# Tokenizer: query chain by halves, keys two whole pairs ahead, pooling spread, token sum on TensorE

**Trace summary.** How to read it: one execution, slowest core, us unless ns; L and a number is a source line. 1 busy time by engine, 2 the same in 40 slices (tenths; PEclk the granted TensorE clock), 3 DMA queues, 4 the chain that set the end, 5 groups by cost and what they waited for, 6 DMA issues and landing times. The chain is left out here.

```text
span 2486.7 us, 39176 instructions
## 1 busy us (share of the span) xinstructions
PE 2024.7 (81%) x12588; PEld 944.7 (38%) x12604; DVE 1736.4 (70%) x3816; ACT 1360.5 (55%) x2426; POOL 604.3 (24%) x631
## 2 busy tenths in 40 slices
PE   6777777877777788887777678777779999999997
PEld 2222222222223565655444445555522222223232
DVE  2777678777688555555799765675667877777776
ACT  4444444444443577776677656656535555555553
POOL 5666667767675000000000001101100000000000
PEclk9988899899899789989899979989779999999999
DMA  4656565666655100000000100000000000000000
GB/s 186 185 170 186 175 183 175 186 191 186 194 164 141 25 1 0 0 0 0 1 0 0 26 1 1 0 0 0 1 0 5 5 8 4 8 8 4 8 5 13
DMA packets 72599, 152.20 MB, mean 61 GB/s; under 512 B 25168, under 2 KB 27216, under 8 KB 64080
## 3 DMA queue, kind: packets, MB, share of 16 engines
q1 hardware_dynamic: 72528, 151.30, 20.5%
HBM read 138.69 MB, written 12.58 MB: 61 GB/s over the span
## 5 line engine op out<-in xcount | busy, mean ns | idle before, releaser
L1860 DVE SCALAR_TENSOR_TENSOR mo_hid<-psum,mo_nb,mo_gbs 128x1024 f32<-128x1024 f32 x256 | 328.2, 1282 | 138.9 <-ACT mo_gbs L1729 98.2
L1729 ACT ACTIVATE mo_gbs<-psum 128x1024 f32<-128x1024 f32 x256 | 261.0, 1020 | 226.7 <-PE psum L1632 226.7
L254 PE MATMUL psum<-tok_x,tok_wkc 64*64 64x256 f32 x2048 | 303.8, 421 | 19.5 <-DVE tok_zp L623 18.8
L609 DVE TENSOR_TENSOR tok_kq<-psum,tok_qs 128x512 f32<-128x512 f32 x256 | 175.7, 686 | 194.6 <-PE psum L254 194.2
L254 PE MATMUL psum<-tok_x,tok_wvc 64*64 64x256 f32 x2048 | 303.4, 421 | 5.6 <-DVE tok_zp L623 5.6
L1647 PE MATMUL psum<-mo_hid,mo_w2c 128*64 128x512 f32 x1024 | 276.6, 618 | 7.5 <-DVE mo_hid L1860 5.3
L1641 PE MATMUL psum<-mo_hs,mo_stage 64*128 64x512 f32 x1024 | 264.1, 594 | 0.3 <-DVE mo_dsel L1915 0.3
L1381 POOL TENSOR_TENSOR ho_mr<-ho_vps,ho_tab 128x256 f32<-128x256 f32 x32 | 23.2, 726 | 927.0 <-ACT ho_vps L1330 926.9
L364 POOL TENSOR_TENSOR tok_zh<-tok_zp 128x256 f32<-128x256 f32 x256 | 194.2, 760 | 222.4 <-DVE tok_zp L623 222.4
L254 PEld LDWEIGHTS psum<-tok_x,tok_wkc 64*64 64x64 f32 x2048 | 134.8, 143 | 242.5 <-issue 209.0
L623 DVE TENSOR_TENSOR tok_zp<-psum,tok_wide 128x512 f32<-128x512 f32 x256 | 174.1, 680 | 2.6 <-DMA tok_wide<-tok_shared 2.4
(11 more groups left out here) (295 smaller groups left out, 4284.6 us busy)
## 6 DMA issues: line engine op xcount, KB each, us to landing
tok_x<-x SPq DMA_DIRECT2D x64, 1024.0 KB, 5.2
tok_wide<-tok_shared SPq DMA_DIRECT2D x256, 256.0 KB, 4.8
tok_shared<-tok_share SPq DMA_DIRECT2D x32, 256.0 KB, 2.0
out<-mo_yb SPq DMA_DIRECT2D x64, 64.0 KB, 1.6
weights_sb<-weights_in SPq DMA_DIRECT2D x1, 1789.0 KB, 8.7
consts_sb<-consts SPq DMA_DIRECT2D x1, 1042.0 KB, 4.9
mo_stage<-experts_up SPq DMA_DIRECT2D x2, 512.0 KB, 6.4
mo_wdown<-experts_down SPq DMA_DIRECT2D x1, 512.0 KB, 8.9
```

The source lines that it names most:

```text
L254: return nc.tensor.matmul(out, lhsT, rhs, start=start, stop=stop, **kw)
L609: V.tensor_tensor(patches(kq[:, c * CH:(c + 1) * CH]), patches(ps[:, KEY[c % 2], :]), over_pixels(qs[:, at:at + CP], CP), ALU.mult).then_i ...
L1729: A(images(gbs[e % 2]), ps[:, GB:GB + 2, :], ACT.Copy).then_inc(S["gbs"], 1)
L1860: V.scalar_tensor_tensor(images(hid[e % 2]), ps[:, at:at + 2, :], nb1[:, e:e + 1], images(gbs[e % 2]), ALU.max, ALU.mult)\
```

**Old kernel.**

| | before |
|---|---|
| time, median of 3 | 2478.46 us |
| the profiled execution's own time | 2488.81 us |
| its span, granted clock | 2486.7 us, 0.919 |
| busy in the span: TensorE, VectorE, ScalarE, GpSimd | 81%, 70%, 55%, 24% |
| GpSimd's work ends (tokenizer over) | between 700 and 820 us |
| one pair, from the scaled copy of one query to that of the next | 23.9 us |

**Reference program.**

```python
x = features.reshape(b, c, h, s, w, s)                       # s = 4
reduce_feats = x.mean((3, 5)).reshape(b, c, hw).transpose(0, 2, 1)
unf = x.transpose(0, 1, 2, 4, 3, 5).reshape(b, c, hw, n).transpose(0, 2, 3, 1)
q = _ln(reduce_feats, ln_q_w, ln_q_b) @ Wq.T                  # one query per patch
kv = _ln(unf, ln_kv_w, ln_kv_b) @ Wkv.T                       # a key and a value per pixel
attn = softmax(einsum('bhpd,bhpnd->bhpn', q * scale, k))      # 8 heads, over the 16 pixels
aggre = einsum('bhpn,bhpnd->bhpd', attn, v).reshape(b, hw, c)
return reduce_feats + aggre @ proj_w.T + proj_b
```

**Change tried.**

- The query chain runs in two halves of 128 patches. Its links stand one or two slots apart: centring in slots 1 and 5, variance in slots 3 and 7, query matmul in slot 6 and in slot 2 of the next step.
- The affine step of the query's layer norm is gone from the chain: the weight's scale is multiplied into the query matrix once (`wqs`), the bias becomes a bias `bq` of the last copy. ScalarE copies the centred query out of PSUM (`qc`).
- Keys are those of pair n + 2 in all eight slots; the second half of the scores moves from slot 1 to slot 0.
- GpSimd's pooling is spread: the first rows of the next pair are added in slots 6 and 7, and the pixel additions come one slot later.
- The token sum (projection plus pooled mean) is made in PSUM by a second matmul with the identity, and ScalarE copies it out; the projection moves from slot 2 to slot 6, from the query's bank to the mean's.
- VectorE's small pieces change places: subtraction of the maximum between key and value of slot 2, denominator in slot 3, shares in slot 4, variance in slot 0; the last two reductions of a pair come in the next step.
- The last two share broadcasts are issued behind the load of the image's second half.

```diff
-SHIFT = 1
+    HT = TOK // 2
-    PROJ = QUERY
+    PROJ = MEAN
@@ sync, step
-                for c in range(NCH):
+                for c in range(NCH - 2):
                     spread_shares(n + 1, (s + 1) % NX, c)
             if more:
                 sp.wait_ge(S["vx"], n * NCH + NCH)
                 load(s, 1, i * NX + (NX + s))
+            if there(n + 1):
+                for c in range(NCH - 2, NCH):
+                    spread_shares(n + 1, (s + 1) % NX, c)
@@ gpsimd, step
                 if j == 0 and there(a):
-                    first_rows(a, sa, 0)
-                if j == 1 and there(a):
-                    pool_rest(a, sa, 0)
+                    columns(a, sa, 0)
                 if j == 2 and there(a):
-                    first_rows(a, sa, 1)
+                    first_rows(a, sa, 1, loads)
                 if j == 3 and there(n + 1):
                     weights_of(n + 1, (s + 1) % NX)
                 if j == 4 and there(a):
-                    pool_rest(a, sa, 1)
-                if there(n):
-                    add_pixels(n, j)
+                    second_rows(a, 1)
+                    columns(a, sa, 1)
+                if j == 6 and there(a + 1):
+                    first_rows(a + 1, s, 0, 16 * (i + 2))
+                if j == 7 and there(a + 1):
+                    second_rows(a + 1, 0)
+                if j == 0:
+                    if there(n - 1):
+                        add_pixels(n - 1, NCH - 1)
+                elif there(n):
+                    add_pixels(n, j - 1)
@@ tensor
+        def query_centre(a, s, h):
+            pe.wait_ge(S["pooled"], 2 * a + h + 1)
+            pe.wait_ge(S["qr"], 2 * a + h)
+            at = s * TOK + h * HT
+            mm(ps[:, QUERY, h * HT:(h + 1) * HT], K("centre"), pooled[:, at:at + HT]).then_inc(S["qc"], 1)
+        def query_variance(a, h):
+            pe.wait_ge(S["qsq"], 2 * a + h + 1)
+            pe.wait_ge(S["qcs"], 2 * a + h + 1)
+            pe.wait_ge(S["qs"], 2 * a + h)
+            mm(ps[:, QUERY, TOK + h * HT:TOK + (h + 1) * HT], K("mean"), qsq[:, h * HT:(h + 1) * HT]).then_inc(S["qv"], 1)
+        def query_linear(a, h):
+            pe.wait_ge(S["qn"], 2 * a + h + 1)
...
+            mm(ps[:, QUERY, TOK + h * HT:TOK + (h + 1) * HT], wqs[:, :], qn[:, h * HT:(h + 1) * HT]).then_inc(S["qq"], 1)
-            mm(ps[:, PROJ, 0:TOK], W("tok_wp"), z[:, :]).then_inc(S["pj"], 1)
+            mm(ps[:, PROJ, 0:TOK], W("tok_wp"), z[:, p * TOK:(p + 1) * TOK], start=True, stop=False)
+            mm(ps[:, PROJ, 0:TOK], K("ident"), base[:, p * TOK:(p + 1) * TOK], start=False, stop=True).then_inc(S["pj"], 1)
@@ tensor, step
-                if j == 0 and there(a):
+                if j == 0 and there(n + 1):
+                    score_mm(n + 1, 1)
+                if j == 1 and there(a):
+                    query_centre(a, sa, 0)
                     mean_mm(a, sa, 0, loads)
-                if j == SHIFT and there(n + 1):
-                    score_mm(n + 1, 1)
                 if j == 2:
-                    if there(n - 1):
-                        project(n - 1)
+                    if there(a - 1):
+                        query_linear(a - 1, 1)
                     if there(a):
                         var_mm(a, 0)
                 if j == 3 and there(a):
+                    query_variance(a, 0)
+                if j == 4 and there(a):
                     mean_mm(a, sa, 1, loads)
                 if j == 5:
+                    if there(a):
+                        query_centre(a, sa, 1)
                     if there(n + 2):
                         score_mm(n + 2, 0)
+                if j == 6:
+                    if there(a):
+                        query_linear(a, 0)
+                    if there(n - 1):
+                        project(n - 1, s - 1)
-                if j == 7 and there(a):
-                    pe.wait_ge(S["qa"], a + 1)
-                    mm(ps[:, QUERY, TOK:2 * TOK], W("tok_wq"), qa[:, :]).then_inc(S["qq"], 1)
+                if j == 7 and there(a):
+                    query_variance(a, 1)
                     var_mm(a, 1)
@@ scalar, step (new order)
+            if there(a - 1):
+                query_rstd(a - 1, 1)
             if there(a):
                 squares(a, sa, 0, loads)
             if there(n + 1):
                 exp_pair(n + 1)
             if there(a):
+                query_square(a, 0)
+            if there(a - 1):
+                query_out(a - 1, (sa - 1) % NX, 1)
+            if there(a):
                 squares(a, sa, 1, loads)
+                query_rstd(a, 0)
                 mean_square(a)
             if there(n + 2):
                 rstd_of(n + 2, (s + 2) % NX)
             if there(a):
+                query_square(a, 1)
+            if there(n):
+                base_of(n, s)
+            if there(n - 1):
+                token(n - 1, i, s - 1)
+            if there(a):
+                query_out(a, sa, 0)
@@ vector, step (new order; s indices shortened as in the kernel)
+                if there(n + 2):
+                    key(n + 2, s + 2, j)
+                if j == 2 and there(n + 1):
+                    shifted(n + 1)
+                if j == 4 and there(n + 1):
+                    shares(n + 1)
                 if there(n):
                     value(n, j)
                 if j == 1 and there(n + 1):
+                    normed_scores(n + 1, s + 1)
+                if j == 3 and there(n + 1):
+                    denominator(n + 1)
+                if j == 1 and there(a - 1):
+                    query_norm(a - 1, 1)
+                if j == 5 and there(a):
+                    query_norm(a, 0)
+                if j == 0 and there(a - 1):
+                    variance(a - 1, sa - 1)
+                if j < 2:
+                    if there(n - 1):
+                        reduce(n - 1, s - 1, NCH - 2 + j)
+                elif there(n):
+                    reduce(n, s, j - 2)
```

More of the change, by code:

```diff
@@ L218, in tokenizer @@
     qsq = sb("tok_qsq", TOK)
+    qc = sb("tok_qc", TOK)
     qr = sb("tok_qr", TOK)
-    qa, qn = qsq, qr
+    qn = qr
     qs = sb("tok_qs", 2 * TOK)
@@ L232, in tokenizer @@
     zh = sb("tok_zh", 4 * CH // 2)
-    z = sb("tok_z", TOK)
+    z = sb("tok_z", 2 * TOK)
     wkc = sb("tok_wkc", P)
     wvc = sb("tok_wvc", P)
+    wqs = sb("tok_wqs", P)
     wks, wvs = kq[:, 0:P], kq[:, P:2 * P]
     small = sb("tok_small", 4)
-    lnq16, bv, pbz = small[:, 0:1], small[:, 1:2], small[:, 2:3]
+    lnq16, bv, pbz, bq = small[:, 0:1], small[:, 1:2], small[:, 2:3], small[:, 3:4]
     ps = psum
@@ L248, in tokenizer @@
     shared = nc.dram_tensor("tok_shared", (2, P, CH), F32, kind="Internal").ap()
-    names = ("prep_dve prep_pe prep_act prep2_pe prep2_act half quarter eighth pooled sq mean mean2 varq low0 var rstd qc qsq qv qr qn qa qq qs base "
+    names = ("prep_dve prep_pe prep_act prep2_pe prep2_act half quarter eighth pooled sq mean mean2 varq low0 var rstd qc qcs qsq qv qr qn qq qs base "
              "kx kq scored s1 top shifted exp den rden er share vx zmul zadd zred pj tok free")
@@ L282, in steps @@
             step(n, n // NX, n % NX)
-    def keyed(n, s, j):
-        return (n + 2, (s + 2) % NX, j - SHIFT) if j >= SHIFT else (n + 1, (s + 1) % NX, NCH + j - SHIFT)
     block = ctx.enter_context(nc.Block())
@@ L333, in _, with first_rows @@
         G = nc.gpsimd
-        def first_rows(a, s, h):
+        def first_rows(a, s, h, loads):
             at = s * PIX + h * HALF
@@ L339, in first_rows, with second_rows, columns @@
             o = half[:, :].rearrange("p (h i w) -> p h i w", i=2, w=IMG)
+            pool.wait_ge(x_in[s][h], loads)
             pool.wait_ge(S["pooled"], 2 * a + h)
             G.tensor_tensor(o, v[:, :, 0:2], v[:, :, 2:4], ALU.add).then_inc(S["half"], 1)
-        def pool_rest(a, s, h):
+        def second_rows(a, h):
             k = 2 * a + h + 1
             v = half[:, :].rearrange("p (h i w) -> p h i w", i=2, w=IMG)
+            q = quarter[:, :].rearrange("p (h w) -> p h w", w=IMG)
             pool.wait_ge(S["half"], k)
-            q = quarter[:, :].rearrange("p (h w) -> p h w", w=IMG)
             G.tensor_tensor(q, v[:, :, 0], v[:, :, 1], ALU.add).then_inc(S["quarter"], 1)
-            pool.wait_ge(S["quarter"], k)
+        def columns(a, s, h):
+            k = 2 * a + h + 1
             q = quarter[:, :].rearrange("p (t j) -> p t j", j=4)
             e = eighth[:, :].rearrange("p (t j) -> p t j", j=2)
+            pool.wait_ge(S["quarter"], k)
             G.tensor_tensor(e, q[:, :, 0:2], q[:, :, 2:4], ALU.add).then_inc(S["eighth"], 1)
+            at = s * TOK + h * HT
             pool.wait_ge(S["eighth"], k)
-            at = s * TOK + h * (TOK // 2)
-            G.tensor_tensor(pooled[:, at:at + TOK // 2], e[:, :, 0], e[:, :, 1], ALU.add).then_inc(S["pooled"], 1)
+            pool.wait_ge(S["base"], past(a - 3))
+            pool.wait_ge(S["qc"], past(2 * a - 6))
```

(157 more changed lines are left out.)

**After the run.** Change in run time: +2.8%.

The change made the kernel slower: 2552.9 us (median of 4 runs, 2548.03 to 2557.38) beside 2482.82 us before (now with a fourth run), a ratio of 1.0276 with a 95% interval of 1.0233 to 1.0319. The forecast was 2398 us, between 2345 and 2448. In the two profiled executions, 2488.81 us before and 2548.03 us after, the last of the 32 exponentials of the tokenizer starts at 798.7 us before and at 857.9 us after: the 59 us between them are lost in the tokenizer.

What follows compares the result with a forecast made beforehand. No engine was taken as full: TensorE and VectorE run in lockstep, held by waits in the tokenizer. 4.5 + 0.7 - 1.1 - 1.6 = 2.5 us a pair, 80 us in 32 pairs: 2478 - 80 = 2398 us, between 2345 and 2448.

Steps and rivals of the forecast that it cites:

- the added matmuls: TensorE in the tokenizer: identity matmul for the token sum, near 0.7 us, and split matmuls, together about 1.1 us a pair.
- the square behind the exponential: Slot 3's new variance matmul waits for a square behind the exponential; shares 1.6 us a pair put back with VectorE's extras.
- VectorE's crowded slots: Tokenizer slots 1 to 3, crowded by VectorE's extras; shares the 1.6 us a pair put back with the late square.
- the variance matmul of slot 3: New TensorE matmul said to wait for a square behind the exponential, which waits for VectorE's subtraction; within the 1.6 us.
- The subtraction that was to crowd VectorE: VectorE's 1.94 us subtraction, named above all among the extras crowding slots 1 to 3; the exponential waits for it.
- The forecast's path to the other side: Query's square and GpSimd's row sums each stall TensorE 2.5 to 3 us a pair: about 2500 us; slower by over 1%: 0.05.
- GpSimd's row sums waiting for loads: Row sums on GpSimd want a load two slots earlier and could stall TensorE for 2.5 to 3 us a pair.
- A split norm, about even: VectorE in the tokenizer loses one 0.41 us sum and gets a split norm, said to come out about even.
- The hoped-for gain: Whole tokenizer: 2.5 us a pair saved, 80 us in 32 pairs, from 2478 to 2398 us.
- two old waits of TensorE: Waits for the query's affine step (21.4 us) and pooled patches (16.6 us): 38.0 us of 200, 4.5 us a pair.
- The clock: Granted clock, 0.91 in the tokenizer; fewer gaps should give back part of it, perhaps 0.7 us a pair.

Runs made afterwards that it cites:

- the kernel with both edits: Changed kernel with the tokenizer's loop written out and the square and copy of the query's first half put before the exponential: 2433.67 us, ratio 0.9791.

**Why the prediction was wrong.**

The kernel took 2552.9 us where 2398 us were forecast and 2482.8 us were measured before. **The main cause of the slowdown is two things of similar size, each shown by undoing it alone: TensorE's loop body grew, and after each jump back to its start TensorE now waits for code to be fetched (53 us, from 2552.9 to 2499.5 us with the loop written out), and the new order on ScalarE puts a square and a copy that TensorE needs behind the exponential (72 us, to 2480.5 us with those two ahead of it).** Without both the kernel takes 2433.7 us, 2.1% less than before (ratio 0.9791 [0.9765, 0.9816]). Of the 155 us between forecast and measurement these two make up 119; the other 36 us (2433.7 against 2398) stand in points 3 and 4 and were not taken apart.

1. *The missing term: code.* The sum priced only the added matmuls, at 1.1 us a pair for all of them. The query and projection matmuls were busy for 107 us over the tokenizer before and, with the identity matmul, for 145 us after, which is 38 us or 1.2 us a pair: that term was right. But the new instructions took a round of TensorE's loop over four pairs from 1591 to 1682 records in the trace. In the trace of before one packet of code arrives between 280 and 760 us, in that of after 38. At the head of one round TensorE stood still for 4.91 and again for 2.69 us, then ran for some microseconds at a granted clock of 0.50 (the 1.2 GHz level), and VectorE waited 10.0 us for keys. The stand-stills of the five rounds' heads add up to 36.6 us; the rest of the 53 us, for which the slow clock behind them is a candidate, was not taken apart. **The failed step: the sum had no term for instructions, it put them at nothing without a reason.** Further kernels show that more instructions are enough, whatever they do: the kernel before, given idle waits that make a round 1631 records long, took 2529.7 us, and 2488.9 us with its loop written out; without those waits and with the loop written out it took 2487.9 us. The Trainium skill, "Runtime: NRT & Kernel Launch", section "Instruction fetch mechanics", says that instructions are fetched in 16 KiB blocks of 256 ahead of use, and that a taken branch whose target lies outside the current window of two blocks must wait for a fetch. The trace agrees in the packet size (0.62 MB in 38) and in the gap after the branch. It doesn't agree in the window: the body of before, 1591 records long, ran about five rounds with one packet. The page also gives TensorE room for 2048 instructions; here the trouble began between 1591 and 1631 records. How records and instructions compare was not settled (the trace shows 40 records for 96 added waits), so no run says how much of that room a loop can use.

2. *The mis-sized term: the square behind the exponential.* The prediction saw that the square of the first half stands behind the exponential and put back 1.6 us a pair for it and for VectorE's crowded slots. It had the cause, but the reader a slot too late and the price too low: it named the variance matmul of slot 3. The variance matmuls hardly waited (0.6 us over the tokenizer), because the query matmul of slot 2, ahead of them on TensorE, already waits for the copy of the *next* half, which follows that same square. It waited 101.1 us in 31 times, 3.3 us each, and putting the square ahead of the exponential was worth 72 us, 2.3 us a pair, on top of the 1.6 us that the sum had already put back for this and for VectorE. (The subtraction that was to crowd VectorE, 1.94 us before, took 0.92 us in the same stretch of the changed kernel.) The forecast's path to the other side (about 2500 us) was a stall of 2.5 to 3 us a pair from this square, and the same again from GpSimd's row sums waiting for loads. The first half came true, and with the loop written out the changed kernel did take 2499.5 us; the second did not as told, TensorE waited only 4.2 us for pooled patches. That path deserved more than the 0.05 given to everything slower by over 1%, since the wait stands in the changed kernel to be read.

3. *"A split norm, about even" was wrong.* The forecast let VectorE lose one sum of 0.41 us and gain about as much by the norm in two halves. The norm read PSUM and one SBUF tile before, 0.41 us for 256 patches; now it reads two SBUF tiles, 128 patches each. Alone it takes 0.28 us. Next to GpSimd's large additions it takes far longer, and in the kernel with both edits the mean of a half is 0.90 us, 1.8 us a pair where the norm and the sum took 0.8 us before. In the kernel after (start us, us):

```profile
406.32 2.34 POOL L343 TENSOR_TENSOR tok_half<-tok_x 128x1024 f32<-128x1024 f32 x1 [0.23 <-DMA tok_x<-x]
...
406.71 2.09 DVE L658 TENSOR_TENSOR tok_qr<-tok_qc,tok_qr 128x128 f32<-128x128 f32 x1
...
408.86 0.49 PE L256 MATMUL psum<-tok_qr,tok_wqs 128*128 128x128 f32 x2 [2.06 <-DVE tok_qr L658]
```

   It ends at 408.80 us, 0.14 us after GpSimd's addition, and TensorE waits 2.06 us for it. Over the tokenizer TensorE waits 43.8 us for the norm. The Trainium skill, "SBUF — State Buffer", section "SBUF: two separate sides", says that a VectorE operation with two SBUF inputs and a GpSimd operation that reads SBUF exclude each other for the whole instruction. The trace agrees: the addition started first, and the norm took 2.09 against 0.28 us. The same clash lengthens point 2: such a norm of 2.19 us stands ahead of the subtraction that the exponential waits for. What it is worth in time was not run by itself.

4. *The hoped-for gain is real but smaller.* The forecast took two old waits of TensorE, 4.5 us a pair, for removed, put 1.6 us a pair back, and came to 80 us won; without what it put back, 131 us. In the kernel with both edits TensorE still waits 58.2 us for pooled patches and 52.8 us for the norm, where the kernel before waited 74.8 and 80.9 us for pooled patches and the affine step. So 111 us of waiting stand where 156 us stood: the waits moved more than they went. The gain is 49 us (2482.8 - 2433.7) instead of 80. GpSimd waits 87.4 us for the image loads there, which it now wants two slots earlier, and 13.1 us in the kernel before; how much of the 58.2 us comes from them was not taken apart.

5. *The clock.* The forecast gave it 0.7 us a pair for fewer gaps, with no row behind the size. Between 20 and 900 us the granted clock went from 0.90 to 0.88 in the changed kernel and to 0.93 in the kernel with both edits, so the direction held only once the new gaps were out. What it was worth was not measured apart.

**What to carry to other kernels.**

Before adding instructions to a large loop, count the body on its largest engine and look at the instruction queue of the profile between two rounds: if nothing arrives now and the body is long, added instructions may be paid for in fetches after every jump back to its start. Packets alone don't tell, for straight code brings them without a gap; packets together with a long wait of TensorE that the profile puts down to "issue" at the head of every round do. When a chain is cut into pieces on an in-order engine, read for each wait what stands ahead of its releaser on that engine; moving a small operation ahead of one that itself waits was worth 72 us here.

**What the runs showed of the hardware.**

- A loop body of TensorE goes from almost no instruction traffic in its rounds (1591 trace records, one packet in about five rounds) to about nine packets of 16 KB a round (1631 records, 96 waits added in the program). That costs 8 us for each jump back (the kernel before with idle waits: 41 us over five) to 11 us (the changed kernel: 53 us). In straight code such packets come too (29 between 280 and 760 us in the kernel before with its loop written out) and cost nothing that could be measured (2487.9 us, and 2488.9 us with the idle waits, against 2483 to 2486 us with the loop).
- 24 waits a pair on a semaphore that already has its value cost TensorE nothing measurable in straight code (ratio 1.0009 [0.9992, 1.0026]); the trace shows only about half of them as records of their own.
- A VectorE operation with two SBUF inputs that takes 0.28 us alone took 2.09 and 2.19 us beside GpSimd additions of 2.34 us that had started before it.
